# The end phase of a decoder layer kernel: another order of closing steps and expert passes

### Which function is being tuned?

```python
x = _layernorm(x + _L0_attn_ref(x, Wqkv, bqkv, Wo, bo))              # 16 heads, window of 64
x = _layernorm(x + _L0_xattn_ref(x, ctx, ctx, Wq, bq, Wk, bk, Wv, bv, gamma, beta))   # own norm inside
x = _layernorm(x + _L0_ffn_ref(x, w_router, wi, wo))
# ffn: 2 groups of 1024 tokens, 8 experts, top 2, capacity 160 tokens for each expert and group
logits = x @ w_router; gate, idx = top_k(softmax(logits), 2)
pos = position of the token among those that chose the same expert (first choices first)
expert_in = dispatch(x)                       # tokens beyond the capacity are dropped
h = relu(expert_in @ wi[e]); expert_out = h @ wo[e]      # 256 -> 1024 -> 256
y = sum over the two choices of gate * expert_out
```

### What was edited?

The slot numbers of the end phase are written anew. The score jobs of the last unit (k = 15) and the second half of those of unit 14 stand 0.6 slots apart. The closing steps of units 14 and 15 get slots of their own (`CLOSING`), those of unit 15 between 206.9 and 211.4 in place of 214.6 to 222. Routing and scatters of group 1 follow at 211.5 to 222.1 (before: 223 to 237.4). Passes begin at other slots, `XT` of a pass stands 2.6 slots into the pass that precedes it (before: 4, behind `H2`), weight and token loads move, and the VectorE part of `EY` is named `EV`, so that it can have a slot apart from the TensorE part. The work of no instruction is changed.

```diff
+CLOSING = {
+    14: ((198.8, "FQ"), (200.0, "R1"), (200.25, "L1"), (201.1, "R2"), (201.3, "L2"), (202.1, "XS"), (202.5, "XR"), (203.5, "RT")),
+    15: ((207.1, "FQ"), (207.9, "R1"), (208.2, "L1"), (208.8, "R2"), (209.0, "L2"), (210.5, "XS"), (210.6, "XR"), (211.4, "RT")),
+}
...
+def t_slot(k, j):
+
+    last = len(UNITS) - 1
+    if k == last:
+        return 199.6 + 0.6 * j
+    if k == last - 1 and j >= 6:
+        return 194 + 0.6 * (j - 6)
+    return first_slot(k) + 18 + j
...
-            add(n0 + 18 + j, "T", k, j)
+            add(t_slot(k, j), "T", k, j)
         add(n0 + 12, "MP", k)
-        add(n0 + 14, "MT", k)
+        add(n0 + 14 if k < last else 195.6, "MT", k)
         for g in range(G):
-            add(n0 + 22.2 + 3 * g, "PV", k, g)
-        add(n0 + 32.6, "YA", k)
-        add(n0 + 32.9, "YB", k)
+            add(n0 + 22.2 + 3 * g if k < last - 1 else t_slot(k, 3 * g + 2) + (1.1 if g < G - 1 else 0.5), "PV", k, g)
+        add(n0 + 32.6 if k < last - 1 else (198.6, 206.9)[k - last + 1], "YA", k)
+        add(n0 + 32.9 if k < last - 1 else (198.7, 207.0)[k - last + 1], "YB", k)
...
-    for n in range(GROUPS):
-        end = first_slot(UNIT_OF[("c", (n + 1) * GB - 1)]) + 41
-        for at, name in ((0, "GA"), (1, "GP"), (2, "GC"), (3, "GD")):
-            add(end + at, name, n)
-        for i in range(TOPK * GT):
-            add(end + 3.1 + 0.75 * i, "GS", n, i)
-    begin = [195, 203, 210]
+    end = first_slot(UNIT_OF["c", GB - 1]) + 41
+    for at, name in ((end, "GA"), (end + 1, "GP"), (end + 2, "GC"), (end + 3, "GD")):
+        add(at, name, 0)
+    for at, name in ((211.5, "GA"), (212.6, "GP"), (212.8, "GC"), (213.0, "GD")):
+        add(at, name, 1)
+    for i in range(TOPK * GT):
+        add(end + 3.1 + 0.75 * i, "GS", 0, i)
+        add(213.1 + 0.6 * i, "GS", 1, i)
+    begin = [194.9, 201.2, 207.5, 213.4]
     while len(begin) < len(PASSES) + 1:
         begin.append(begin[-1] + 5.4)
-    for x, t in enumerate(begin):
-        if x < len(PASSES):
-            add(t, "H0", x)
-            add(t + 2, "H1", x)
-            add(t + 3.2, "H2", x)
-            add(184.5 + x if x < 2 else begin[x - 2] + 1.9, "EL", x)
-            add(begin[0] - 1 if x == 0 else begin[x - 1] + 4, "XT", x)
-        if x > 0:
-            add(t + 0.8, "EY", x - 1)
-            add(t + 1.5, "ES", x - 1)
-    for i in range(WSLOTS):
-        add(first_slot(12 + i) + 30.5, "WL", i)
-        add(begin[i + 1] + 1, "WL", i + WSLOTS)
+    h_slots = {0: (194.9, 195.9, 197.2), 1: (201.2, 203.0, 204.8), 2: (208.4, 209.6, 210.4)}
+    e_slots = {0: (199.0, 199.2, 199.5), 1: (207.3, 208.6, 209.2), 2: (212.2, 213.2, 216.2), 3: (begin[4] + 0.8, begin[4] + 0.81, 222.3)}
+    t_slots = {0: 194.0, 1: 198.9, 2: 207.2, 3: 211.0}
+    l_slots = {0: 184.5, 1: 185.5, 2: 196.9, 3: 200.0, 4: 204.9, 5: 209.3, 6: 216.3, 7: 222.4}
+    for x in range(len(PASSES)):
+        t = begin[x]
+        for name, at in zip(("H0", "H1", "H2"), h_slots.get(x, (t, t + 2, t + 3.2))):
+            add(at, name, x)
+        add(t_slots.get(x, begin[x - 1] + 2.6), "XT", x)
+        add(l_slots.get(x, begin[x - 3] + 1.9), "EL", x)
+        t = begin[x + 1]
+        for name, at in zip(("EY", "EV", "ES"), e_slots.get(x, (t + 0.8, t + 0.81, t + 1.5))):
+            add(at, name, x)
+    for i in range(WSLOTS):
+        add(first_slot(12 + i) + 30.5 if i < 2 else (197.3, 206.5)[i - 2], "WL", i)
+        add(200.3 if i == 0 else begin[i + 1] + 1, "WL", i + WSLOTS)
         add(begin[E + i + 1] + 1, "WL", E + i)
```

More of the change, by code:

```diff
@@ L89, in in_order @@
             late = 2 if b == B - 1 else 0
-            for at, name in ((-19, "KC"), (-18, "CK"), (late - 11.5, "XC"), (late - 10.2, "QC"), (late - 9.2, "SC"), (late - 6, "XA"), (10, "VC"),
-                             (33.3, "FQ"), (34.4, "R1"), (35.2, "L1"), (37, "R2"), (37.7, "L2")):
+            for at, name in ((-19, "KC"), (-18, "CK"), (late - 11.5, "XC"), (late - 10.2, "QC"), (late - 9.2, "SC"), (late - 6, "XA"), (10, "VC")):
                 add(n0 + at, name, k)
-            for at, name in ((38.4, "XS"), (38.5, "XR"), (40, "RT")) if b == B - 1 else ((39.4, "XS"), (39.5, "XR"), (40.9, "RT")):
-                add(n0 + at, name, k)
+            for at, name in CLOSING.get(k, ((n0 + 33.3, "FQ"), (n0 + 34.4, "R1"), (n0 + 35.2, "L1"), (n0 + 37, "R2"), (n0 + 37.7, "L2"),
+                                            (n0 + 39.4, "XS"), (n0 + 39.5, "XR"), (n0 + 40.9, "RT"))):
+                add(at, name, k)
@@ L1069, in H1, with EV @@
                     .then_inc(released("H1", x), 1)
-            def EY(x, _, layer, b):
+            def EV(x, _, layer, b):
                 bank = computed(dve, "EY", x)
@@ L1103, in _ @@
                   "FQ": FQ, "L1": L1, "L2": L2, "WO": WO, "L3": L3, "RT": RT, "GA": GA, "GC": GC, "GD": GD,
-                  "H1": H1, "EY": EY, "FM": FM, "FF": FF})
+                  "H1": H1, "EV": EV, "FM": FM, "FF": FF})
         @block.gpsimd
```

### Where does the old version spend its time?

One profiled execution on the slowest core, in us unless ns is written; L12 is line 12 of the kernel. 1 busy time (PEld: TensorE's weight loads), 2 busy tenths in 40 slices (PEclk: granted clock), 3 DMA queues, 4 the chain that ended last, 5 costly groups with the idle time before them and its releaser, 6 DMA issues. The chain is left out here.

```text
span 668.9 us, 12843 instructions
## 1 busy us (share of the span) xinstructions
PE 541.1 (81%) x5092; PEld 418.3 (63%) x5092; DVE 338.9 (51%) x952; ACT 218.0 (33%) x491; POOL 147.5 (22%) x160
## 2 busy tenths in 40 slices
PE   5076868889899999898997788999687877989970
PEld 4054546666666766676665555777576766878860
DVE  3363516567578778776797577642233110232113
ACT  2011425254264455445553244533010011222103
POOL 4010012011021030041043720011023662231320
PEclk9676969899899999999999988999786997999995
DMA  4996924844925926845468263374564222788214
GB/s 126 205 202 110 263 42 66 112 49 66 123 39 87 135 40 82 108 64 88 55 84 120 73 168 98 113 255 148 192 200 143 58 38 47 234 265 253 22 13 136
DMA packets 56760, 78.97 MB, mean 118 GB/s; under 512 B 9294, under 2 KB 49357, under 8 KB 53628
## 3 DMA queue, kind: packets, MB, share of 16 engines
q1 hardware_dynamic: 42524, 39.64, 35.8%
q10 hardware_dynamic: 8032, 33.21, 15.4%
q0 software_dynamic: 6144, 5.29, 4.8%
HBM read 40.32 MB, written 13.74 MB: 81 GB/s over the span
## 5 line engine op out<-in xcount | busy, mean ns | idle before, releaser
L916 DVE TENSOR_REDUCE negm<-nat 128x4 f32<-128x512 f32 (+2 forms) x192 | 120.1, 641 | 99.5 <-PE nat L499 92.5
L733 ACT ACTIVATE probs<-byk 128x512 f32<-128x512 f32 (+1 forms) x192 | 106.1, 563 | 121.1 <-PE byk L499 115.6
L499 PE MATMUL nat<-arena 96*128 96x128 bf16 (+2 forms) x512 | 74.3, 248 | 0.0
L499 PE MATMUL byk<-arena 99*128 99x128 bf16 (+2 forms) x512 | 72.1, 243 | 0.0
L1170 POOL TENSOR_TENSOR resk<-fk,parts_k 128x512 f32<-128x512 f32 x8 | 9.3, 1160 | 227.1 <-ACT fk L675 192.6
L499 PEld LDWEIGHTS nat<-arena 96*128 96x128 bf16 x512 | 47.1, 102 | 16.9 <-issue 3.4
L495 PE MATMUL nat<-window_q,identb 128*128 128x384 bf16 (+1 forms) x96 | 36.0, 375 | 26.6 <-DMA arena<-parts_k 19.7
L499 PEld LDWEIGHTS byk<-arena 99*128 99x128 bf16 x512 | 45.8, 99 | 17.7 <-issue 1.5
L637 PE MATMUL work<-yn_T,arena 128*128 128x160 f32 x256 | 42.4, 321 | 11.6 <-DMA arena<-in_ffn_wi 6.6
L637 PE MATMUL work<-woT,arena 128*128 128x160 f32 x256 | 45.2, 335 | 4.2 <-issue 4.0
L637 PEld LDWEIGHTS work<-yn_T,arena 128*128 128x128 f32 x256 | 38.3, 203 | 13.1 <-DMA arena<-in_ffn_wi 6.8
(11 more groups left out here) (189 smaller groups left out, 945.6 us busy)
## 6 DMA issues: line engine op xcount, KB each, us to landing
arena<-parts_q SPq DMA_DIRECT2D x96, 128.0 KB, 5.0
arena<-parts_k SPq DMA_DIRECT2D x96, 128.0 KB, 5.2
arena<-in_ffn_wi ACTq DMA_DIRECT2D x12, 1024.0 KB, 5.3
arena<-in_ffn_wo ACTq DMA_DIRECT2D x12, 1024.0 KB, 8.7
expert_x<-fq ACTq DMA_DIRECT2D x1, 2600.0 KB, 12.3
v_s<-expert_x SPq DMA_DIRECT2D x20, 130.0 KB
xres<-in_x ACTq DMA_DIRECT2D x1, 2048.0 KB, 26.7
token_y<-xres SPq DMA_DIRECT2D x8, 256.0 KB, 4.7
```

The lines of the kernel that those rows point to most:

```text
L499: last = nc.tensor.matmul(bank[:, i * w:(i + 1) * w], lhsT, rhs, start=False, stop=(i == heads - 1), skip_group_check=True)
L733: nc.scalar.activation(dst, src, ACT.Exp, scale=0.25).then_inc(exp_ready, 1)
L916: V.tensor_reduce(dst, src, AX, ALU.max, negate=True).then_inc(nat_free[job % 2], 1)
```

### How fast was the old version?

| | |
|---|---|
| time, median of 3 runs | 664.65 us (662.62 to 668.88) |
| span of the profiled execution | 668.9 us (its time 668.88 us) |
| TensorE (PE) busy | 541.1 us, 81% |
| VectorE (DVE) busy | 338.9 us, 51% |
| ScalarE (ACT) busy | 218.0 us, 33% |
| GpSimd (POOL) busy | 147.5 us, 22% |
| PE busy between 440 and 669 us | 178.16 us |
| mean DMA rate | 118 GB/s |

### Did it help?

New time over old: 0.9502, so faster.

The kernel after takes 630.46 us (median of 4 runs, 629.38 to 636.53) against 664.97 us before (median of 4, 662.62 to 668.88). The ratio is 0.9502, 95% interval 0.9462 to 0.9542: 5.0% faster. The profiled execution spans 629.4 us.

What follows compares the result with a forecast made beforehand. TensorE, working in fixed order, was taken to set the end phase's time, its idle time nearly all waiting. Waits gave 23 us and clock 3, against 4 for stores and 2 for scores: 664.65 - 26 + 6 = 645 us, range 636 to 655.

Steps and rivals of the forecast that it cites:

- Waits at the pass boundaries: End phase, before the first hidden layer of twelve passes: transposing tokens inside the pass before takes about 8 of 9.0 us away.
- Weights of the fourth pass: TensorE's wait for expert weights, whose arena slot frees only with the last unit's scores: closing that unit earlier gains 6.6 us.
- The last layer norm: TensorE's wait for the norm in the end phase: closing the last unit ahead of passes 2 and 3 gains 2.3 of 2.9 us.
- Tokens of the second group: TensorE's wait for the second group's tokens: scatter of group 1 starting two passes earlier gains 4.1 us.
- The routing choice: TensorE's 3.6 us wait for the routing choice: loses perhaps 2 us, since one expert product now covers it.
- Clock: Granted clock fell to 0.72 where TensorE stood idle for weights; fewer such gaps give an estimated 3 us more.
- Stores blocked by the scatters: GpSimd's scatters delay the store of pass 3 to some 37 us after the choice; pass 5 needs its buffer after about 30: 4 us charged.
- Faster scores: Scores of the last unit, placed faster but bound by the exponentials: a cost of 2 us.

### Why was the prediction right in direction and too small in size?

The prediction was 645 us (636 to 655); measured were 630.46 us. Its mechanism, fewer waits of TensorE, was right; several terms of its sum were mis-sized, the clock's the most. The main cause of the gain is that TensorE no longer waits in the end phase, and that its clock no longer falls behind such waits. From the transpose of the first pass's tokens to the end of the last expert product the kernel before took 223.65 us in a second trace of it (190.92 busy) and the kernel after 189.20 us (180.40 busy). That is 34.4 us: 23.9 of waiting and 10.5 of busy time, for the same matmuls. Of the parts that were put back singly the largest is the early routing of the second token group: with only that put back the kernel took 654.72 us, 21 us of the gain. The earlier closing steps were not put back by themselves; what they gave is read from the waits that are gone.

- **Waits at the pass boundaries, where a pass's tokens were transposed only just before, 8 of 9.0 us taken off: right, with an interaction not seen.** With the late transposes put back alone, twelve waits of 9.2 us in all came back and the kernel took 645.34 us, 12 us of the gain. With the early transposes alone the old kernel gained 7.7 us, but its wait for the second group's tokens grew from 9.4 to 12.1 us.
- **Weights of the fourth pass, 6.6 us: right.** That wait is gone.
- **The last layer norm, 2.3 of 2.9 us: mis-sized.** Only 0.6 us went. The wait for the norm of the last unit fell from 2.3 to 0.5 us, but the one for the unit before it, whose closing steps moved too, grew from 0.6 to 1.8 us.
- **Tokens of the second group, 4.1 us: mis-sized.** The wait was measured as what was left over in one execution, in which two groups of small output matmuls took 3.6 and 3.7 us in place of 1.1. A second trace of the same kernel, without them, had 9.4 us. In the new, faster order the old routing slots cost a wait of 19.2 us. The time from the choice of experts to the tokens is mostly GpSimd's: 16 scatters of tokens with stores of passes between them. With the scatters in one row ahead of the stores and the transposes early, in an otherwise old kernel, the wait was 1.2 us (12.1 with the early transposes alone) and the ratio to before 0.9712 (0.9884).
- **The routing choice, 2 of 3.6 us: too careful.** One expert product covers it fully; there is no such wait in the kernel after.
- **Clock, "an estimated 3 us more": the step that failed most.** Busy time fell by 10.5 us. I had looked at one window with PEclk 0.72; the old phase had four long waits (weights, norm, choice, tokens) and each was followed by slow products. In the second trace of before the 12 matmuls of a hidden part took 3.57, 3.03, 3.54 and 3.54 us behind them, against 1.79 to 1.90 us in the kernel after: some 6 us more from these four rows alone. The other slow rows behind the same waits (8 matmuls in 2.45 us in place of 1.35, expert products of 3.97 to 4.51 us in place of 3.62, and transposes) add some 4 us, which makes up the 10.5. A single wait of 5.33 us put into the kernel after, by one late weight load, gave back 2.2 us of slow products besides itself, with a granted clock (PEclk) of 0.50 in the 3.5 us behind it. The Trainium skill, page "TensorE: Matmul & The Clock Gate", section "Part 1: The HAM clock gate", calls the throttled state the default, which activity releases. By that rule work that resumes after idle time can start slow and dense work stays fast. The traces agree for that wait, with PEclk 0.50 behind it, and for the passes of the kernel after, with 1.00; a wait of 2.36 us in the kernel after had no slow work behind it.
- **Stores blocked by the scatters, 4 us charged: the delay was right, its price wrong.** I put the landing of the fourth pass's store 37 us behind the choice. VectorE, which needs it before it drains the expert product of the sixth pass, went on 35.4 us behind the choice (512.80 after 477.38 us), 1.2 us after that product had ended:

```profile
512.80 0.21 DVE L1100 TENSOR_SCALAR target<-v_s,spare 128x1 uint32<-128x1 f32 x1 [8.61 <-DMA token_y<-ynat_s,target]
```

  TensorE did not wait, since it still had part of the next hidden layer and a transpose ahead of the matmuls that needed the same PSUM bank (the memory that holds a product until it is copied out). What I did not name is the 2.4 us at the third pass, where VectorE does the routing steps before it drains an expert product.
- **Faster scores, 2 us charged: near in size, not in place.** The waits for ScalarE's exponentials are 1.1 us (0.7 and 0.4), where the old order had 0.7; those for its copies of the attention output (L764), which the prediction did not name, are 1.6 us, where it had 0.5. Together that is 1.5 us more.

The terms that were missed, clock 7.5, tokens 5.3, stores 4.0 and choice 1.6 us, less the new wait of 2.4 us, make 16.0 us. The norm takes off 1.7 us, the other small terms nearly cancel. The gap to the forecast is 14.5 us.

The rows of the second trace of before on which the clock point rests, 469 to 550 us (timeline of TensorE; the idle time before in brackets):

```profile
469.25 3.57 PE L637 MATMUL work<-yn_T,arena 128*128 128x160 f32 x12 [6.24 <-DMA arena<-in_ffn_wi]
...
483.55 1.11 PE L439 MATMUL work<-ident,xres 128*128 128x128 f32 x4 [2.31 <-DVE xres L994]
484.46 3.03 PE L637 MATMUL work<-woT,arena 128*128 128x160 f32 x12
...
498.50 2.45 PE L637 MATMUL work<-woT,arena 128*128 128x160 f32 x8
...
502.62 3.54 PE L637 MATMUL work<-yn_T,arena 128*128 128x160 f32 x12 [0.57 <-issue]
505.95 4.36 PE L651 MATMUL work<-arena,xT 128*128 128x256 f32 x16
...
546.68 3.54 PE L637 MATMUL work<-woT,arena 128*128 128x160 f32 x12 [0.57 <-issue]
550.01 4.51 PE L651 MATMUL work<-arena,ws 128*128 128x256 f32 x16
```

Of the four rows of 12 matmuls the first two stand behind the waits for weights and for the norm, the last two behind those for the choice and for the tokens. The short 0.57 us in the brackets of the last two is not what slowed them: other passes have the same 0.57 us and 1.87 us of work.

Left open: why two groups of small output matmuls of one execution of the old kernel were drawn out. They did not come again in its second trace.

### What carries over to other kernels?

A wait in a table is what one execution had left over when two chains met; ask how long the other chain is (here the scatters and stores in GpSimd's list), because time saved ahead of the meeting point can move into that wait (2.7 of 8.6 us here, with the early transposes alone). Then move the start of that chain, or clear its list, together with the saving: transposes alone gave 1.2%, with the scatters in one row 2.9%, with everything 5.0%. When counting waits of TensorE, add for each long one the slow products behind it, read from the same rows: some 2 us for one of 5 us here, nothing for waits of 0.6 to 1.2 us; in between it went either way.

### What did the runs show of the hardware?

- The granted clock does not follow from the length of the last wait alone. A wait of 2.31 us in the kernel before was followed by 12 matmuls in 3.03 us, and with only the routing put back late a wait of 1.74 us was followed by 12 in 3.25 us. In the kernel after, a wait of 2.36 us was followed by this:

```profile
481.71 1.90 PE L659 MATMUL work<-yn_T,arena 128*128 128x160 f32 x12 [2.36 <-DVE r_s L1103]
```

  at PEclk 1.00. The runs do not show what made the difference.

- GpSimd is held 0.98 us by each scatter of 128 rows and 1.56 us by each adding store, with 0.30 us between; the 16 scatters took 21.6 us even with no store between them (506.50 to 528.12 us). The Trainium skill, page "DMA: Bandwidth & Descriptors", section "SWDGE vs HWDGE vs iDMA", says that a GpSimd core computes the descriptors of these DMAs in software. By that rule their issue takes the engine's own time, and the trace agrees: a list of DMAs on GpSimd is work of an engine, and its order matters as TensorE's does.
